# 208 tiles in place of 224 in an expert loop: sixteen tiles shared by halves of two experts, and a third accumulator

## The edit

Each expert's rows are now counted in halves of 64. Full pairs of halves fill up to 192 "plain" tiles (pairs beyond 192 spill into the mixed ones), and one tile in each of the first sixteen rounds of eight (position 4) is "mixed": its rows 0 to 63 are one expert's, its rows 64 to 127 another's. The loop has 26 rounds and not 28. In a mixed tile gate, up and down run as pairs of matmuls with 64-column stationaries that write partitions 0 to 63 and 64 to 127 of the same bank. The second expert's gate, up and main down weights, and both experts' 48-row rests, are copied SBUF to SBUF by DMAs that ScalarE issues ahead of its sigmoids in positions 1 to 4 of a round; gate/up wait for one of these copies, and the down product for the others. The second half's results go by an indirect DMA of their own to a third accumulator, which is zeroed in the first stage and loaded and added in the tail: 24 loads of 512 KB in place of 16. The table has more lists and is made by longer chains of small VectorE operations, between other work. In the tail the shared expert's products use three pairs of banks in place of two, and their order is changed. The diff, cut:

```diff
@@ -34,10 +34,15 @@
 REGION = T + P
 ROW = D + 1
 NROWS = E * REGION + P
-NTILES = (T * TOPK + E * (P - 1)) // P
 UNROLL = 8
 SLOTS = 4
-NT = -(-NTILES // UNROLL) * UNROLL
+MIXED, MIX_AT = E // 2, 4
+PLAIN = T * TOPK // P
+NT = PLAIN + MIXED
+assert NT % UNROLL == 0 and 2 * P * PLAIN + 2 * P * MIXED >= 2 * (T * TOPK + E * (HALF - 1))
+ROWS_AT, EXPERTS_AT, HALF_ROWS_AT, HALF_EXPERTS_AT = 0, NT, 2 * NT, 2 * NT + 2 * MIXED
+LISTED = 2 * NT + 4 * MIXED
+HALF_WEIGHTS = 4
...
@@ -50,6 +55,7 @@
 SETS = 2
 HEADROWS = 32
 WD_PARTS = 4
+ACCS = 3
...
@@ -419,6 +425,8 @@
                 few = E // NSPAN
                 sp.dma_start(g["rows_d"][bass.ds(i * (few * REGION), few * REGION), :].rearrange(
                     "(e r) d -> r e d", r=REGION)[0:P], bc(pad_row[:], 1, few)).then_inc(g["padded"], 16)
+                sp.dma_start(acc_d[2][bass.ds(i * (T // NSPAN), T // NSPAN), :].rearrange("(t p) d -> p t d", p=P),
+                             bc(zeros[:], 1, T // NSPAN // P)).then_inc(zeroed, 16)
 
             def next_input(j):
...
@@ -1389,14 +1443,17 @@
             find_rows()
             take_output(0, 0)
             hidden(0, 1, 2)
-            make_table()
+            lay_lists()
             for i, s in EARLY[2:-1]:
                 hidden(i, s, 0)
                 take_output(*before_it(i, s))
-                for n in range(1, 3):
-                    hidden(i, s, n)
                 if (i, s) == EARLY[2]:
-                    read_table()
+                    count_halves()
+                hidden(i, s, 1)
+                if (i, s) == EARLY[2]:
+                    make_table()
+                hidden(i, s, 2)
+            read_table()
             for n in range(3):
                 hidden(*EARLY[-1], n)
 
@@ -1442,12 +1499,15 @@
                 gate_up(i, s, 0)
                 down(*before_it(i, s))
                 gate_up(i, s, 1)
+                if (i, s) == EARLY[3]:
+                    pe.wait_ge(table_made, 1)
+                    for n, at, few in ((0, ROWS_AT, P), (1, ROWS_AT + P, NT - P), (2, EXPERTS_AT, P),
+                                       (3, EXPERTS_AT + P, NT - P), (4, HALF_ROWS_AT, 2 * MIXED),
+                                       (5, HALF_EXPERTS_AT, 2 * MIXED)):
+                        ins = nc.tensor.matmul(pb[0:1, 7, at:at + few], table[:, n:n + 1], ident[:, 0:few],
+                                               start=True, stop=True)
+                    ins.then_inc(table_turned, 1)
                 gate_up(i, s, 2)
-                if (i, s) == EARLY[2]:
-                    pe.wait_ge(table_made, 1)
-                    for n in range(4):
-                        ins = nc.tensor.transpose(pb[0:1, 7, n * P:(n + 1) * P], table[:, n:n + 1], ident[:])
-                    ins.then_inc(table_turned, 1)
...
+        s2 = [wd[:].rearrange("p e k d -> p (e k d)")[:, 4 * D * k:4 * D * (k + 1)].rearrange("p (t d) -> p t d", t=4)
+              for k in range(NBLK)]
         s0, s1 = ([piece(4 * D).rearrange("p (t d) -> p t d", t=4) for _ in range(NBLK)] for _ in range(2))
...
 
@@ -1528,15 +1596,26 @@
 
             @block.sync
             def _(sp):
-                def one_round(r, first):
+                def one_round(r, first, mixed):
                     for s in range(SLOTS if first else 0, UNROLL):
+                        z = s % SLOTS
+                        if mixed and s == MIX_AT:
+                            rows = [sp.value_load(flat[0:1, bass.ds(HALF_ROWS_AT + h + 2 * r, 1)], min_val=0,
+                                                  max_val=NROWS - P) for h in range(2)]
+                            apart(sp, h_made[s % 2], use(*off(r, s, -SLOTS)) + 1, passed)
+                            sp.dma_start(xe[z][0:HALF, :], rows_d[bass.ds(rows[0], HALF), :]).then_inc(row_loaded[z], 16)
+                            sp.dma_start(xe[z][HALF:P, :], rows_d[bass.ds(rows[1], HALF), :]).then_inc(half_loaded, 16)
+                            if not first:
+                                apart(sp, half_added, 16 * r, passed)
+                            sp.dma_start(other_token[:], rows_d[bass.ds(rows[1], HALF), D - 1:ROW].bitcast(U32))\
+                              .then_inc(half_weights, 16)
+                            continue
                         row = sp.value_load(flat[0:1, bass.ds(UNROLL * r + s, 1)], min_val=0, max_val=NROWS - P)
 
-                        z = s % SLOTS
                         apart(sp, h_made[s % 2], use(*off(r, s, -SLOTS)) + 1, passed)
                         sp.dma_start(xe[z], rows_d[bass.ds(row, P), :]).then_inc(row_loaded[z], 16)
                         if s % 2:
-                            e = sp.value_load(flat[0:1, bass.ds(2 * P + UNROLL * r + s, 1)], min_val=0, max_val=E - 1)
+                            e = sp.value_load(flat[0:1, bass.ds(EXPERTS_AT + UNROLL * r + s, 1)], min_val=0, max_val=E - 1)
                             sp.dma_start(rest[s // 2], down_w[bass.ds(e, 1), P:M, :].rearrange("o p d -> (o p) d"))\
                               .then_inc(row_loaded[z], 16)
 
@@ -1546,22 +1625,25 @@
                     sp.dma_start(acc_d[0][at:at + SP_TOK, :].rearrange("(t p) d -> p t d", p=P),
                                  ys[:]).then_inc(sh_stored[s], 16)
 
+                one_round(0, True, True)
+                with sp.Fori(1, MIXED) as r:
+                    one_round(r, False, True)
+                with sp.Fori(MIXED, ROUNDS) as r:
+                    one_round(r, False, False)
+
                 i, s = blocks[-2]
-                sp.wait_ge(y_ready[s], FREE + i)
+                sp.wait_ge(ye_ready[0], use(MIXED - 1, MIX_AT) + 1)
                 sp.dma_start(xs[s][:], x2nT_d[:, :, (2 * i + s) * SP_TOK:(2 * i + s + 1) * SP_TOK])\
                   .then_inc(xs_loaded[s], 16)
-
-                one_round(0, True)
-                with sp.Fori(1, ROUNDS) as r:
-                    one_round(r, False)
                 for z in range(SLOTS):
                     sp.wait_ge(added[z], 16 * (NT // SLOTS))
+                sp.wait_ge(half_added, 16 * MIXED)
 
                 def rows_of(dram, k, t0=0, t1=4):
                     return dram[k * SP_TOK + t0 * P:k * SP_TOK + t1 * P, :].rearrange("(t p) d -> p t d", p=P)
 
                 def load_sums(k):
-                    for n, dst in enumerate((s0, s1)):
+                    for n, dst in enumerate((s0, s1, s2)):
                         sp.dma_start(dst[k], rows_of(acc_d[n], k)).then_inc(sums_loaded[k % SUMS], 16)
 
                 def store_sum(k):
...
+                def one_round(r, first, mixed):
                     for s in range(UNROLL):
 
                         z = s % SLOTS
                         if not (first and s < 2):
                             apart(pool, added[(s - 2) % SLOTS], 16 * held(*off(r, s, -2)) + 16, passed)
                         apart(pool, ye_made[s % 2], use(r, s) + 1, passed)
+                        if mixed and s == MIX_AT:
+                            pool.indirect_dma_start(
+                                acc_d[s % 2][:, :],
+                                bass.IndirectOffsetOnAxis(ap=token[s][0:HALF], axis=0),
+                                ye[z][0:HALF], None, compute_op=ALU.add).then_inc(added[z], 16)
+                            if not first:
+                                apart(pool, half_added, 16 * r, passed)
+                            apart(pool, half_weights, 16 * HALF_WEIGHTS * (r + 1), passed)
+                            pool.indirect_dma_start(
+                                acc_d[2][:, :],
+                                bass.IndirectOffsetOnAxis(ap=other_token[:, 1:2], axis=0),
+                                ye[z][HALF:P], None, compute_op=ALU.add).then_inc(half_added, 16)
+                            continue
                         pool.indirect_dma_start(
...
@@ -1625,21 +1722,47 @@
                     nc.scalar.activation(hT[p][:], pb[:, 4 + p, 0:(1 + p) * P], ACT.Copy)\
                       .then_inc(hT_made[p], 1)
 
-                def one_round(r, first, last):
+                def expert_of(r, h):
+
+                    return act.value_load(flat[0:1, bass.ds(HALF_EXPERTS_AT + h + 2 * r, 1)], min_val=0, max_val=E - 1)
+
+                def half_rest(h, e):
+                    act.dma_start(half_rests[h], wd[0:MR, bass.ds(e, 1), 1, :].rearrange("p o d -> p (o d)"))\
+                       .then_inc(half_weights, 16)
+
+                def one_round(r, first, last, mixed):
                     for s in range(UNROLL):
                         p = s % 2
                         if not (last and s == UNROLL - 1):
                             turned_in(*off(r, s, 1))
+                        if mixed and s == 0:
+                            first_e, e = expert_of(r, 0), expert_of(r, 1)
+                        if mixed and s == 1:
+                            if first:
+                                act.wait_ge(y_ready[early[-1][1]], FREE + early[-1][0] + 1)
```

(151 more changed lines are left out.)

124 lines of the change are left out of this document (80 added, 44 removed).

## What the kernel has to compute

```python
g = jnp.einsum('th,ehm->etm', xf, gate_w)
u = jnp.einsum('th,ehm->etm', xf, up_w)
eo = jnp.einsum('etm,emh->eth', jax.nn.silu(g) * u, down_w)
routed = jnp.einsum('te,eth->th', combine, eo)          # combine: six entries a token
shared = jax.nn.silu(xf @ sh_gate_w) * (xf @ sh_up_w) @ sh_down_w
return (routed + shared).reshape(b, s, h)
```

## Where the time went without the edit

| what | value |
|---|---|
| time, median of 3 (lowest to highest) | 1059.74 us (1059.23 to 1062.14) |
| time of the profiled execution | 1056.76 us |
| its span | 1054.7 us |
| PE (TensorE) busy | 1015.6 us, 96% |
| weight loads (PEld) busy | 687.8 us, 65% |
| VectorE (DVE), ScalarE (ACT), GpSimd (POOL) busy | 567.9, 389.5, 542.5 us |
| granted TensorE clock | 0.997 of full speed |
| accumulator loads of the tail (wgu<-acc_d) | x16, 512.0 KB each |
| first and last gate/up matmul of the loop (start) | 458.9 and 996.5 us |
| start of the first accumulator load | 1013.98 us |

### Profiler output for the unedited kernel

One profiled execution on the slowest core, in us unless ns is written; L12 is line 12 of the kernel. 1 busy time (PEld: TensorE's weight loads), 2 busy tenths in 40 slices (PEclk: granted clock), 3 DMA queues, 4 the chain that ended last, 5 costly groups with the idle time before them and its releaser, 6 DMA issues.

```text
span 1054.7 us, 24300 instructions
## 1 busy us (share of the span) xinstructions
PE 1015.6 (96%) x6140; PEld 687.8 (65%) x6141; DVE 567.9 (54%) x1858; ACT 389.5 (37%) x1018; POOL 542.5 (51%) x448
## 2 busy tenths in 40 slices
PE   7999999999999879999999999999999999999997
PEld 6776776767777536566666666666666666666644
DVE  3557676576765655344554544445545454545445
ACT  2444535445354221123343333333333334333310
POOL 2000637356373557416666666666666666666620
PEclk9999999999999999999999999999999999999999
DMA  8223637366373568747667677666677777776679
GB/s 243 62 67 99 200 107 221 119 178 200 104 219 99 182 198 232 221 128 117 121 118 119 119 120 120 118 122 116 119 121 122 118 119 120 119 120 119 98 189 329
DMA packets 147457, 151.93 MB, mean 144 GB/s; under 512 B 15360, under 2 KB 139232, under 8 KB 147424
## 3 DMA queue, kind: packets, MB, share of 16 engines
q0 software_dynamic: 41472, 54.65, 31.0%
q1 hardware_dynamic: 98624, 89.95, 29.3%
q10 hardware_dynamic: 7328, 6.90, 2.5%
HBM read 75.44 MB, written 76.01 MB: 144 GB/s over the span
## 4 chain that ended last, share of the span: by engine, by line
PE 55%; DMA 1%; DVE 1%; issue 0%; SPq 0%; ACT 0%; DVEq 0%
PE banks L1764 25%; PE banks L1773 9%; PE banks L1778 6%; PE banks L1752 6%; PE banks L1790 3%; PE banks L1808 3%; PE banks L1823 2%; DMA acc_d<-ys 0%; DMA wd<-in_L_ffn_down_w 0%; DMA xp<-rows_d 0%; DVE ys L1688 0%; PE banks L1781 0%; SPq L1533 0%; DVE wgu L1706 0%; DVE wgu L1724 0%
## 5 line engine op out<-in xcount | busy, mean ns | idle before, releaser
L1605 POOL DMA_INDIRECT acc_d<-ye,token x224 | 349.2, 1559 | 223.9 <-DMA acc_d<-ye,token 98.3
L259 POOL DMA_INDIRECT rows_d<-xp,slots x192 | 186.2, 970 | 236.5 <-issue 155.1
L1764 PE MATMUL banks<-wgu,xeT 128*128 x896 | 304.3, 462 | 0.0
L1764 PEld LDWEIGHTS banks<-wgu,xeT 128*128 128x128 f32 x896 | 153.5, 191 | 48.6 <-issue 0.2
L1669 DVE COPY token<-xp 128x1 uint32<-128x1 uint32 x224 | 34.5, 154 | 261.4 <-ACT sg L1634 261.4
L1619 ACT ACTIVATE xeT<-banks 128x256 f32<-128x256 f32 x224 | 85.8, 383 | 159.3 <-PE banks L1752 154.5
L1634 ACT ACTIVATE sg<-banks 128x177 f32<-128x177 f32 x224 | 71.5, 319 | 182.7 <-PE banks L1764 182.7
L1773 PE MATMUL banks<-wd,hT 128*128 x448 | 134.1, 381 | 0.0
L948 PE MATMUL banks<-xnT,wqk 128*128 128x256 f32 x512 | 118.0, 382 | 0.0
L1674 DVE SCALAR_TENSOR_TENSOR hp<-hg,sg,banks 128x176 f32<-128x176 f32 x336 | 103.1, 335 | 8.0
L948 PEld LDWEIGHTS banks<-xnT,wqk 128*128 128x128 f32 x512 | 95.1, 190 | 16.8 <-issue 5.2
(11 more groups left out here) (208 smaller groups left out, 1155.8 us busy)
## 6 DMA issues: line engine op xcount, KB each, us to landing
xp<-rows_d SPq DMA_DIRECT2D x224, 128.5 KB
wgu<-acc_d SPq DMA_DIRECT2D x16, 512.0 KB, 8.4
wgu<-in_L_ffn_gate_w SPq DMA_DIRECT2D x16, 352.0 KB
wgu<-in_L_ffn_up_w SPq DMA_DIRECT2D x16, 352.0 KB
wd<-in_L_ffn_down_w SPq DMA_DIRECT2D x112, 48.0 KB
rows_d<-pad_row SPq DMA_DIRECT2D x8, 514.0 KB, 10.1
xt<-in_L_attn_x SPq DMA_DIRECT2D x16, 256.0 KB, 3.5
xr<-in_L_attn_x SPq DMA_DIRECT2D x16, 256.0 KB, 3.7
```

The source lines that it names most:

```text
L259: pool.indirect_dma_start(R["rows_d"][:, :], bass.IndirectOffsetOnAxis(ap=R["slots"][:, p, b * ST + t, k:k + 1], axis=0), R["xp"][p][b][:, ...
L1605: pool.indirect_dma_start(acc_d[s % 2][:, :], bass.IndirectOffsetOnAxis(ap=token[s][:], axis=0), ye[z][:], None, compute_op=ALU.add).then_ ...
L1764: ins = nc.tensor.matmul(pb[:, 2 + p, 0:WIDE], xeT[p][:, k, :], wgu[:, bass.ds(e, 1), k, :].rearrange("p o c -> p (o c)"), start=(k == 0), ...
```

## Measured

New time over old: 1.0232, so slower.

The changed kernel is slower: the ratio to the kernel before is 1.0232, with a 95% interval of 1.0198 to 1.0267: it is clearly slower, while whether by more than 2% the interval leaves open. Its median is 1094.8 us (1084.3 to 1102.91) beside 1060.48 us (1059.23 to 1062.14) of the kernel before. Its own executions spread far more than those of the kernel before, and along with the granted clock (1084.3 us at a mean of 0.982, 1102.9 us at 0.968); the ratio rests on the two executions at the higher clock (1084.3 and 1089.0 us). The profiled execution took 1084.3 us, with a span of 1082.4 us, 27.7 us longer than before.

What follows compares the result with a forecast made beforehand. The prediction took TensorE to bound the expert loop. Its terms, -38.4 + 17.6 + 10 + 1 = -9.8 us, gave 1049.5 us, with a range of 1037 to 1065 us.

Steps and rivals of the forecast that it cites:

- Sixteen tiles fewer take 38.4 us off: Expert loop: TensorE spends 2.40 us a tile, so sixteen fewer tiles take 38.4 us from the chain.
- The 64-column halves run side by side: Mixed tiles' gate, up and down: the two column halves overlap, so little of their extra matmul time is paid.
- the rival that made the change slower by a lack of overlap: Mixed tiles: halves run one after another, 2.8 us each, 45 us in all, about 1077 us; chance of slower 0.24.
- A mixed tile costs 1.1 us in forms of tiling: Mixed tiles on TensorE: form changes, imperfect overlap and the unpaired rest product cost 1.1 us each, 17.6 us in all.
- The copies and waits cost nothing: Loop's weight copies: they have three tiles to land and ScalarE already waits for TensorE, so given nothing.
- The tail costs 10 us: Tail: DMA queues are full, so eight more third-accumulator loads cost up to 11.5 us, taken as 10 us.
- 1 us for the longer table and the extra zeroing: Table making and accumulator zeroing: the additions lie beside other work and cost 1 us.

## Looking back

### Why the prediction was wrong

The prediction was 1049.5 us, a gain of 10 us (its terms add up to -9.8 us, which from 1059.74 us gives 1049.9 us and not 1049.5); the kernel became 2.3% slower. The main cause is a wait that the sum did not hold. In each mixed round SyncE's in-order DMA queue waits for the landing of the previous mixed tile's add into the third accumulator, before it may overwrite that tile's token numbers, and the rows of the next plain tile stand behind that wait. TensorE turns those rows ahead of the mixed tile's gate and up, so it idles: 23.6 us over fifteen rounds, and the mixed round takes 22.66 us where a plain one takes 19.25 us. With only that token load moved two row loads further down the queue the wait fell to 2.3 us, a mixed round to 20.83 us, and the kernel from a ratio of 1.0232 to one of 0.998 (0.9962 to 0.9999), 2.5% of the time. That wait, with the falls of the clock that went with it, turned a change that would have been level with the kernel before into a loss.

Step by step:

- **Sixteen tiles fewer take 38.4 us off.** Right. Plain rounds stayed at 19.25 us (19.24 before), so a tile is worth 2.4 us as forecast.
- **The 64-column halves run side by side.** Right, and the rival that made the change slower by a lack of overlap did not happen: gate and up of a mixed tile take 1.34 us where a plain tile takes 1.19 us. The Trainium skill, "TensorEngine Tiling (Array Packing)", section Key Properties, says that tiles operate independently and run in parallel; by that rule the trace agrees, with starts 0.01 us apart.
- **A mixed tile costs 1.1 us in forms of tiling.** Near, but not all that a mixed tile costs. With the queue's wait gone a mixed round took 20.83 us, 1.6 us more than a round of before (19.24 us). Of this 0.36 us is the step into tile 3, the one ahead of the mixed tile (2.42 us for 2.06 us), in which TensorE waits for the mixed tile's own two row loads; with the copies cut to one partition that step was 2.06 us. The other 1.2 us is TensorE's work, the step into the mixed tile 0.23 us longer (2.97 us for 2.74 us) and later steps 0.14, 0.30 and 0.67 us longer (2.20, 2.36 and 3.44 us for 2.06, 2.06 and 2.77 us), against 0.15 us less in the step from tile 0 to tile 1. The largest part is the 48-row rests: they took 1.21 us for a pair of tiles in place of 0.63 us, since one tile's rest no longer runs beside the other's. The Trainium skill, "TensorEngine Tiling (Array Packing)", section Key Properties, also says that a change of tiling mode drains TensorE; how much of the 1.2 us is that and how much the lost pairing was not separated.
- **The copies and waits cost nothing.** This is the step that failed. It looked at whether ScalarE and the copies had time, and had no term for what was new in SyncE's queue: a wait ahead of loads that other tiles need. It cost 1.8 us a mixed round (22.66 - 20.83), 27 us over fifteen. The copies had a part in it: with each of the four weight copies cut to one partition the wait was still there but shorter, 16.3 us and not 23.6 us, and the indirect DMA that the queue waits for landed 3.39 us after its issue and not 4.33 us. A mixed round took 21.56 us in that run.
- **The tail costs 10 us.** Right in size, 10.8 us (51.5 for 40.7 us from the first accumulator load), and in cause: with the third accumulator's loads and adds left out it was 38.7 us. The clock fell mostly after TensorE's last matmul and cost at most 1.5 us of this.
- **1 us for the longer table and the extra zeroing.** Right where the clock was as before. The loop's first sigmoid comes at 464.0 us for 460.3 us, 3.7 us later, but most of that goes with the clock of that execution: its mean from 340 to 400 us was 0.89 for 0.94. With the same code ahead of the loop and a mean of 0.94, in the run with the copies cut, the first sigmoid came at 461.3 us, 1.0 us later than before. The programs' text has the table at 46 linked VectorE operations in place of 18 (not the 43 given behind the diff); TensorE waits 1.9 to 2.4 us for VectorE next to them in all four kernels with the new table, and not in the one before. What belongs to the table and what to the zeroing was not tested.
- **A cost outside the sum: the clock.** TensorE now idles in the mixed rounds, and in three of fifteen the granted clock fell to 1.2 GHz just behind the wait, and the round took 23.8 to 24.2 us for 22.1 to 22.7 us. That is some 5 us in the profiled execution, part of the 27 us above. The kernel's uneven times go with it: its four executions took 1084 to 1103 us at mean clocks of 0.982 down to 0.968, and with the token load moved ten took 1056 to 1062 us at 0.985 to 0.990.

The books: -38.4 us for the tiles, fifteen mixed rounds of 3.4 us and a first one of 0.4 us make +52, the start +3.7 and the tail +10.7, in all +28 us for 27.7 measured in the span. With 27 us less for the wait the kernel stands about where it stood before, and the 10 us forecast are still missing. Some 8 us of them are the mixed rounds, 1.6 us dearer each and not 1.1 us; the tail's 10.7 us and these had already eaten most of the 38.4 us.

### What to carry to other kernels

When a change adds a DMA that reuses a small buffer, follow its wait into the queue that issues it, and ask whose loads stand behind it there: a free engine and an early issue do not help if the queue is in order. Place such a load behind the loads that the bottleneck engine needs next, as late as its own user permits. And weigh an extra accumulator by its tail first: where loads and stores fill the DMA queues already, its bytes are paid nearly in full.

### What the runs showed of the hardware

Pairs of 64-column f32 matmuls with different weights and different moving data ran side by side almost for free (1.34 us for 1.19 us). With TensorE idle for 1.3 to 2.0 us once in each round, the granted clock fell to 1.2 GHz within 1.2 us of the end of that idle time in three of fifteen rounds in one execution and in seven in another with the same loop. It fell in none of the fifteen where the idle time was 0.9 to 1.1 us in all but one round, and in none with it gone. And, over fifteen rounds each, the queue that waited for an indirect add of 64 rows to DRAM went on 4.2 to 4.5 us after the add's issue where copies of 353, 128 and twice 48 KB inside SBUF ran in the round, and 3.3 to 3.5 us after it where these were cut to one partition.
